# Three-stage kernel: the Mamba stage rebuilt as slots, its output product in three rounded passes, its weights loaded during the attention stage

## The diff under test

In `mamba` the phases and `ORDER` are replaced by slots: each row has eight slots for its tiles and a ninth for the turn to the next row. A tile goes through five slots: projection; transpose, scan and weighing; state and outputs; gate and split; output product. The eight output products of a row accumulate in four PSUM banks tile by tile, with `u` and the weights split for three passes. The carried state is multiplied with C weighted by the prefix decay (GpSimd), and accumulates on the inner product in PSUM, two heads apart. The scan writes where the decay was loaded. The raw input weights and their norm are loaded by `layer0`'s queue once its last query is summed, into memory (`shared`) that `layer0` used for x and its parts; the weights' block is gone, and its splits stand in the one block. The decay rows, the y loads and scaling, and the splits of the output weights move to slots.

```diff
+SHARED = 10240
...
+        x_in = sb("x_in", [P, KT, S])
+        xs = [sb(f"x{h}", [P, 2, KT, S], F32R) for h in "hl"]
...
-        x_in = sb("x_in", [P, KT, S])
-        xs = [sb(f"x{h}", [P, 2, KT, S], F32R) for h in "hl"]
+        win = shared[:, 0:KT * (2 * CONVD + HM - 2 * NS)].rearrange("p (k n) -> p k n", k=KT)
+        norm = shared[:, win.shape[1] * win.shape[2]:win.shape[1] * win.shape[2] + KT]
         qt = sb("qt", [P, QR, S])
...
+                if t == SLOTS:
+                    w.wait_ge(q_summed, last(rows - 1))
+                    e.dma_start(norm, tiles(a["norm1"]), allow_slow_non_contiguous=True).then_inc(norm_loaded.sem, 16)
+                    e.dma_start(win, wide(a["Win"])).then_inc(win_loaded.sem, 16)
...
+    PER = MI + 1
+    X, ZX, ST, Y, ACC = 0, 1, 2, 3, 4
+    LATE = S - P
+    GR = 3
...
+        sb("shared", [P, SHARED])
+        wi = [sb(f"wi{h}", [P, KT, DC + HM], F32R) for h in "hl"]
...
+        dtb_loaded, am_loaded = s.dma("dtb_loaded"), s.dma("am_loaded")
+        wi_high, wi_low, am_exp, am_ready = s.one("wi_high"), s.one("wi_low"), s.one("am_exp"), s.one("am_ready")
+        y, ri = sb("y", [P, TQ, D]), sb("ri", [P, TQ])
...
-        ORDER = "SPSPPSPPSSPSSSSSPPSSPSSSPPSSPSSSPPSSPSSASPPSSPSASSPPSPSSSSAASSASAASSAAAAAAOOAAAFFOFO"
+        SLOTS = range(-1, PER * rows + 5)
+
+        def tile_of(t):
+
+            b, m = divmod(t, PER)
+            return [(b, m)] if 0 <= b < rows and m < MI else []
...
+                def project(b, bank, column, width, summed):
+                    w.wait_ge(yt_low, b * TQ + TQ - 1)
...
+                def state(b, m):
+                    i = b * MI + m
+                    w.wait_ge(bk_ready, b)
+                    w.wait_ge(xw_ready, i)
+                    w.wait_ge(h_step, i - 1)
+                    w.wait_ge(dtT_ready, b)
+                    w.wait_ge(dl_ready, b)
+                    if m == MI - 1 and b + 1 < rows:
+                        w.wait_ge(dt_biased, b + 1)
+                    for c in range(TQ - 1):
+                        done = e.matmul(ps[:, ST, c * P:(c + 1) * P], bk[:, c, :], xw[:, c, :], start=True, stop=True)
...
+                def outputs(b, m):
+                    i = b * MI + m
+                    w.wait_ge(xp_ready, i)
+                    w.wait_ge(gm_ready, i)
+                    w.wait_ge(w_ready, i - 1)
+                    w.wait_ge(bk_ready, b)
+                    w.wait_ge(h_step, i)
+                    w.wait_ge(cp_ready, i)
+                    for c in range(TQ):
+                        for j in range(2):
+                            rows_j = slice(j * 64, (j + 1) * 64)
+                            done = e.matmul(ps[rows_j, Y, c * P:(c + 1) * P], xp[:, i % 2, c, rows_j], gm[:, i % GR, j, c * P:(c + 1) * P], start=True, stop=(c == 0))
+                        for j in range(2 if c else 0):
+                            rows_j = slice(j * 64, (j + 1) * 64)
+                            done = e.matmul(ps[rows_j, Y, c * P:(c + 1) * P], hs[:, c - 1, rows_j], cp[:, i % 2, j, (c - 1) * P:c * P], start=False, stop=True)
+                    done.then_inc(y_summed.sem, 1)
+
+                def project_out(b, m, q):
+                    i = b * MI + m
+                    w.wait_ge(wo_low, m)
+                    w.wait_ge(u_low, i)
+                    if m == 0:
+                        w.wait_ge(o_ready, (b - 1) * TQ + q)
+                        w.wait_ge(so_ready, b - 1)
+                    done = mm3(e, ps[:, ACC + q, :], [u_[:, i % 2, q * P:(q + 1) * P] for u_ in us], [w_[:, m, :] for w_ in wo], m == 0, m == MI - 1)
+                    if q == TQ - 1:
+                        done.then_inc(o_step.sem, 1)
+
+                def turn_y(b, q):
...
+                for t in SLOTS:
+                    for b, m in tile_of(t - 2):
+                        state(b, m)
+                    for b, m in tile_of(t - 1):
+                        turn_x(b, m)
+                    for b, m in tile_of(t):
+                        project_x(b, m)
+                    for b in batch_at(t, 1):
...
-                            last = e.matmul(ps[:, 5 + q % 2, :], u[:, k, q * P:(q + 1) * P], wo[:, k, :], start=(k == 0), stop=(k == MI - 1))
-                        last.then_inc(o_summed.sem, 1)
-                        if q == 0:
-                            w.wait_ge(ssq_added, b)
-                            w.wait_ge(h_step, b)
-                            for c in range(TQ):
-                                last = e.matmul(ps[:, 7, c:c + 1], ssq[:, c * P:(c + 1) * P], ones[:], start=True, stop=True)
-                            last.then_inc(so_summed.sem, 1)
-                        yield
-
-                turns(ORDER, LAGS, rows, A=prepare, F=lambda b: inner(b, [0]), P=lambda b: inner(b, range(1, MI)), S=scan, O=out)
+                        for b in made_ready(t):
...
+                        if q == 2:
+                            for b in batch_at(t, 1):
...
+                        for b, m in tile_of(t - 4):
+                            project_out(b, m, q)
+                    for b, m in tile_of(t):
+                        project_z(b, m)
+                    for b, m in tile_of(t - 2):
+                        outputs(b, m)
+                    for b in batch_at(t, 0):
+                        turn_small(b)
+                    for b in batch_at(t, 3, 1):
+                        total_squares(b)
+                    for b in made_ready(t):
+                        project(b, X, CC, P, cb_summed)
+                        w.wait_ge(h_step, b * MI - 2)
+                        w.wait_ge(dl_ready, b - 1)
+                        project(b, ST, DC, HM, dt_summed)
+                        project(b, ZX, BC, P, cb_summed)
...
+                def join(b, m):
+                    i = b * MI + m
+                    w.wait_ge(y_summed, i)
+                    w.wait_ge(u_high, i - 2)
+                    w.wait_ge(u_squared, i - 2)
+                    w.wait_ge(u_low, i - 2)
+                    e.scalar_tensor_tensor(out=u[:, i % 2, :], in0=xs[:, i % 3, :], scalar=skip[:, m:m + 1], in1=ps[:, Y, :], op0=ALU.mult, op1=ALU.add).then_inc(w_ready.sem, 1)
...
+                def split_u(b, m):
+                    i = b * MI + m
+                    w.wait_ge(u_high, i)
+                    w.wait_ge(o_step, i - 2)
+                    e.tensor_tensor(us[1][:, i % 2, :], u[:, i % 2, :], us[0][:, i % 2, :].bitcast(F32), ALU.subtract).then_inc(u_low.sem, 1)
...
+                def weigh_c(b, m, j):
+                    i = b * MI + m
+                    w.wait_ge(prefix_loaded[i % 2], i // 2)
+                    w.wait_ge(cb_ready, b, 0)
+                    e.tensor_tensor(cp[:, i % 2, j, :], ct[:, P:S], cp[:, i % 2, j, :], ALU.mult).then_inc(cp_ready.sem, 1)
...
+                for t in SLOTS:
+                    for b, m in tile_of(t - 3):
+                        gate(b, m)
+                    for b, m in tile_of(t - 1):
+                        for weigh in (weigh_state, weigh_gram, weigh_c):
+                            for j in range(2):
+                                weigh(b, m, j)
+                    for b, m in tile_of(t - 3):
+                        i = b * MI + m
...
+                def spread_rows(b, m):
                     i = b * MI + m
                     w.wait_ge(decay_stored, b)
-                    if i >= 2:
-                        w.wait_ge(l_ready, 0, 2 * (i - 2) + 1)
...
-                    i = b * MI + m
+                    w.wait_ge(y_summed, i - GR)
...
-                    for j in range(2):
-                        e.dma_start(pb[j * 64:(j + 1) * 64, m % 2, :], scratch["prefix"][b, 2 * m + j:2 * m + j + 1, :].broadcast_to([64, S])).then_inc(prefix_loaded[m % 2].sem, 16)
...
+                    w.wait_ge(y_summed, i - 2)
+                    e.dma_start(cp[:, i % 2, :, :], scratch["prefix"][b, 2 * m:2 * m + 2, P:S].unsqueeze(0).broadcast_to([P, 2, LATE])).then_inc(prefix_loaded[i % 2].sem, 16)
+
+                def load_wo(m):
+                    w.wait_ge(y_turned, m % TQ)
+                    w.wait_ge(wo_low, m - TQ)
+                    e.dma_start(y[:, m % TQ, :], wide(a["Wout"])[:, m, :]).then_inc(wo_loaded[m % TQ].sem, 16)
...
-    layer0(nc, a, scratch, rows)
-    mamba(nc, a, scratch, rows)
+    with nc.sbuf_tensor("shared", [P, SHARED], F32) as shared:
+        pass
+    layer0(nc, a, scratch, shared, rows)
+    mamba(nc, a, scratch, shared, rows)
     layer1(nc, a, scratch, out, rows)
 
...
```

More of the change, by code:

```diff
@@ L247, in sync_program, with layer0 @@
                 w.wait_ge(stored, rows - 1)
-def layer0(nc, a, scratch, rows):
+def layer0(nc, a, scratch, shared, rows):
     SLOTS = rows * KT
@@ L729, in mamba, with part @@
-        bt, ct, bk, g = sb("bt", [P, S]), sb("ct", [P, S]), sb("bk", [P, TQ, P]), sb("g", [P, S])
-        v, ex, ul = sb("v", [P, S]), sb("ex", [P, S]), sb("ul", [P, S])
+        places = iter(range(0, SHARED, S))
+        def part(*shape):
```

(184 more changed lines are left out.)

648 lines of the change are left out of this document (244 added, 404 removed).

## The program it belongs to

```python
resid = x
zxbcdt = _rms(x, norm_w) @ in_proj_w                 # 512 x 2320
z, dt = zxbcdt[..., :1024], softplus(zxbcdt[..., -16:] + dt_bias)
xBC = silu(conv4(zxbcdt[..., 1024:2304]))            # x (1024), B (128), C (128)
decay = exp(dt * -exp(A_log))                        # 16 heads of 64
# per position: h = h * decay + (dt * x) outer B;  y = h . C
u = _rms((y + D_skip * xh) * silu(z), gnorm_w)
return resid + u @ out_proj_w                        # 1024 x 512
```

## Where the time went without the edit

| | |
|---|---|
| time, median of 3 | 3461.89 us (3459.77 to 3462.15) |
| profiled execution, time / span | 3464.15 / 3462.3 us |
| granted TensorE clock, mean | 0.956 |
| TensorE busy | 3160.6 us (91%) |
| VectorE / ScalarE / GpSimd busy | 65% / 40% / 39% |
| DMA | 314.41 MB, mean 91 GB/s |

### One profiled run, no edit

How to read it: one execution, slowest core, us unless ns; L and a number is a source line. 1 busy time by engine, 2 the same in 40 slices (tenths; PEclk the granted TensorE clock), 3 DMA queues, 4 the chain that set the end, 5 groups by cost and what they waited for, 6 DMA issues and landing times. The chain is left out here.

```text
span 3462.3 us, 47208 instructions
## 1 busy us (share of the span) xinstructions
PE 3160.6 (91%) x17096; PEld 2229.8 (64%) x17096; DVE 2241.9 (65%) x3916; ACT 1388.7 (40%) x2999; POOL 1356.1 (39%) x1357
## 2 busy tenths in 40 slices
PE   8789999981899999999999999999999858999998
PEld 7645555541666766676677667667766636777775
DVE  2168989872756865775686568657756646666643
ACT  1146777752222222222232222222222237666663
POOL 0037999982433532453354235324423501111110
PEclk9989999995999999999999999999999979999999
DMA  4422333323212221222222222212212154445422
GB/s 124 120 82 90 101 100 104 105 65 111 86 57 71 71 83 60 78 76 65 71 65 87 63 73 71 80 56 72 88 64 71 54 177 129 129 150 167 136 86 96
DMA packets 197495, 314.41 MB, mean 91 GB/s; under 512 B 69504, under 2 KB 69760, under 8 KB 196752
## 3 DMA queue, kind: packets, MB, share of 16 engines
q1 hardware_dynamic: 191712, 310.58, 28.3%
q10 hardware_dynamic: 5552, 0.82, 0.2%
HBM read 233.00 MB, written 78.32 MB: 90 GB/s over the span
## 5 line engine op out<-in xcount | busy, mean ns | idle before, releaser
L91 PE MATMUL mb_ps<-mb_yh,mb_wih 128*128 128x512 f32 x1216 | 517.0, 425 | 8.9 <-ACT mb_g L934 3.8
L93 PE MATMUL mb_ps<-mb_yh,mb_wil 128*128 128x512 f32 x1216 | 483.2, 397 | 0.0
L92 PE MATMUL mb_ps<-mb_yl,mb_wih 128*128 128x512 f32 x1216 | 481.1, 396 | 0.0
L996 DVE SCALAR_TENSOR_TENSOR mb_cv<-mb_ps,mb_cw,mb_cv 128x511 f32<-128x511 f32 (+2 forms) x480 | 359.1, 748 | 180.4 <-ACT mb_cv L949 124.0
L882 PE MATMUL mb_ps<-mb_wo,mb_u 128*128 128x512 f32 x1024 | 453.3, 596 | 3.2 <-POOL mb_u L1161 3.2
L1149 POOL TENSOR_TENSOR mb_xw<-mb_xp,mb_lm 128x192 f32<-128x192 f32 x256 | 131.5, 514 | 827.0 <-DVE mb_xp L1078 827.0
L882 PEld LDWEIGHTS mb_ps<-mb_wo,mb_u 128*128 128x128 f32 x1024 | 193.9, 191 | 224.3 <-issue 216.8
L1153 POOL TENSOR_TENSOR mb_gm<-mb_lm,mb_g 128x512 f32<-128x512 f32 x256 | 328.8, 1285 | 0.0
L1073 DVE TENSOR_TENSOR_SCAN mb_lm<-mb_de,mb_ps 128x512 f32<-128x512 f32 x256 | 298.3, 1206 | 3.5 <-POOL mb_xw L1149 3.5
L1593 POOL TENSOR_TENSOR l_sc<-l_sc,l_rs 128x616 f32<-128x616 f32 x64 | 77.9, 1217 | 515.8 <-DVE l_rs L1571 515.8
L91 PEld LDWEIGHTS mb_ps<-mb_yh,mb_wih 128*128 128x128 f32 x1216 | 230.0, 189 | 73.2 <-DVE mb_cv L996 11.1
(11 more groups left out here) (213 smaller groups left out, 6541.8 us busy)
## 6 DMA issues: line engine op xcount, KB each, us to landing
mb_de<-scratch_decay SPq DMA_DIRECT2D x128, 512.0 KB
mb_pb<-scratch_prefix SPq DMA_DIRECT2D x256, 128.0 KB, 3.0
l_x_in<-in_xT SPq DMA_DIRECT2D x64, 256.0 KB, 2.6
l_xb<-in_x SPq DMA_DIRECT2D x64, 256.0 KB, 3.0
scratch_y<-l_y SPq DMA_DIRECT2D x64, 256.0 KB, 3.4
mb_y<-scratch_y SPq DMA_DIRECT2D x64, 256.0 KB, 4.2
scratch_o<-mb_o SPq DMA_DIRECT2D x64, 256.0 KB, 2.3
l_o_in<-scratch_o SPq DMA_DIRECT2D x64, 256.0 KB, 5.8
```

The lines of the kernel that those rows point to most:

```text
L91: e.matmul(out, w[0], x[0], start=start, stop=False)
L92: e.matmul(out, w[0], x[1], start=False, stop=False)
L93: return e.matmul(out, w[1], x[0], start=False, stop=stop)
L996: e.scalar_tensor_tensor(out=cv[:, ring, n:S], in0=ps[:, bank, 0:S - n], scalar=cw[:, j, k:k + 1], in1=cv[:, ring, n:S], op0=ALU.mult, op1 ...
```

## On the chip

Faster: a run takes 1.6% less time than it did.

The changed kernel takes 3406.96 us (median of 4 runs, 3403.82 to 3411.21) against 3460.83 us of the kernel before in the same comparison: ratio 0.9844, 95% interval 0.983 to 0.9859, 54 us faster. Forecast were 3325 us in a range of 3265 to 3410. The time lies just inside the range and the direction is right, but the gain is 54 us where 137 were forecast. Counted at 2%, a kernel 1.6% faster is "the same", to which the prediction had given 0.02.

What follows compares the result with a forecast made beforehand. The prediction took TensorE to bound the kernel between about 870 and 2780 us. From 3462 us it took 92 (output product), 25 (waits) and 25 (start), and added 5 (drain): 3325 us, range 3265 to 3410.

Steps and rivals of the forecast that it cites:

- output product in three rounded passes: Mamba output projection on TensorE: 0.70 us a product instead of 0.88 in plain f32, 92 us less for 512 products.
- waits in the slots: TensorE's waits at the carried state and smaller ones can largely go: 3 us a row, 48 in all, 25 counted.
- start: Start of the Mamba stage: weights already in place, y loads begin near 807 us, splits delay first projection; about 25 us gained.
- drain: Drain of the five slots: costs perhaps 5 us.
- every product has about a whole slot for its operands: TensorE products in the slots: operands have about a whole slot to be ready, so waits can largely go; 25 us counted.
- The strongest way to the other side: Strict slot order lets scan, weighing, carry, output chain stand: 144 us per microsecond, two end at 3613 us; slower given 0.08.
- The turn of the row: Turn of a batch: chain for dt, B and C is short of time, so only 25 of 48 us are taken.

Runs made afterwards that it cites:

- the kernel without the stall: Changed kernel with the next row's y asked for ahead of the spread of the decay rows in the SyncE queue; 3272.77 us, ratio to before 0.9445.

## Afterwards

### Why the prediction was wrong about the gain

The forecast was 3462 - 92 (output product in three rounded passes) - 25 (waits in the slots) - 25 (start) + 5 (drain) = 3325 us. The measured time was 3407 us.

- **The main cause of the missing gain is a stall that the new order made: ScalarE's scaling of the next row's y stood ahead of the silu of x and z, and waited, 11.4 us in the slot looked at, for a load that the queue issued only near the end of the slot.** TensorE's transposes stood about 6 us a row behind it, and the clock fell: in the stall looked at, 0.52 of full speed was granted in the 5 us that hold most of it and 0.80 in the next five, and the products behind it ran at the lower of TensorE's two levels (1.2 GHz, where the upper is 2.4) for some 2.6 us. With the load asked for one step earlier in the queue the kernel took 3272.8 us, with the scaling put behind the silus 3274.7 us. The stall cost 134 us, 8.9 us a row: 5.3 idle and 3.6 at the lower clock, of which some 2.3 stand right behind the stall and the rest at the turn to the next row, where the low clock went with the stall for a reason that is not shown. Without it the kernel is 5.5% faster than before, for 1.6% with it.
- The step that failed was "every product has about a whole slot for its operands". It was said of the tile's own chain (scan, weighing, carry, output), and holds there: in the row looked at, the slots behind the stall follow each other at 11.37 us, with TensorE never waiting between them. It was not asked of the work for the next row that the orders of ScalarE and of the queue interleave. The strongest way to the other side was a chain that stands in each slot, one microsecond on 144 slots. What came was nine microseconds in one slot of nine, and not from a chain of the tile at all.
- The output product was mis-sized: 92 us forecast, at 0.18 us a product. The slots show 0.157 (11.37 us against 12.00 with the plain product), 81 us for 512. With the three passes put back to one plain f32 product the kernel takes 60 us more where the stall is removed, since at the turn to the next row a faster product only lengthens TensorE's wait for the next row's chain (3.38 us a turn for 2.24). With the stall in place it takes 53 us more: there the faster product also meets the low clock at nine of eleven turns, where the plain product meets it at none. The price of plain f32 had been taken as busy time over count, the price of the passes as the step between starts; the slots put both in one currency.
- The turn of the row was named as short of time and it is: with the stall gone 4.5 us a row of idle time are left, nearly all there, for 5.5 (118.89 x (1 - 1144.11/1200)) in the kernel before. So the 25 us for waits were too many as idle time. But the row of the kernel without the stall has 8.7 us less busy time than the kernel before (113.4 to 104.7), of which the product explains 8 x 0.63 = 5.0. Of the other 3.6 about 3 fit the clock: the kernel before was granted 0.97 from 1200 to 2400 us, with a stretch at the lower level in each row that costs 2.9 us, and the kernel without the stall 1.00. That gain was not in the sum; it is read from the traces and was not tried alone.
- The start was right in sum, 26.7 us in the trace for 25, but not in its reason: with the load put back at the head of the Mamba stage only 10 us were lost. More than a third of the gain comes from the single block.
- The drain was forecast as 5 us of loss, and the stage's end gained 21.3 us. The kernel before ends with the whole output product of the last row, while the slots have it done tile by tile. That is read from the two traces and was not tried alone.
- That 3407 us lies inside the range is luck: a stall of 134 us that nobody had priced was made up in part by gains that were not in the sum, the clock in the rows and the 26 us between a drain that lost 5 and one that gained 21.

The tail of the kernel before (stretch, its length, busy us of TensorE, weight loads, VectorE, ScalarE and GpSimd, granted clock, DMA share, GB/s):

```profile
2740.00:2765.00 25.00, 17.82 (x74) 11.34 (x74) 9.62 (x22) 2.40 (x4) 10.97 (x10) 0.66 0.03 10
```

Between 2740 and 2765 us TensorE waits 7.2 of 25 us and is granted 0.66 of its clock, and the output product, begun at 2755, runs to 2786. The changed kernel is busy for 39.9 to 40.0 us in each 40 us from 2620 to 2700, and only then it waits, 10.8 of 32 us:

```profile
2700.00:2732.00 32.00, 21.23 (x161) 16.56 (x159) 9.98 (x20) 6.70 (x13) 17.60 (x15) 0.96 0.13 46
```

### What to carry to other kernels

When work for the next row is woven into a pipeline of slots, follow every wait of an in-order engine that does not belong to the tile: ask when its load is issued, what the queue waits for ahead of it, and what stands behind it on the waiting engine. Put such work behind whatever the bound engine needs, or its load ahead of any wait; either alone was worth 4% here. A stall of a few microseconds on TensorE is to be priced with the slower products that follow it, here 2.3 us right behind a stall of 6.3, and the price of a shorter product is to be read from the period of a slot, and counted only in the slots that it bounds.

### What the hardware showed beyond that

The VectorE split of u, with the same shape each time, took from 671 to 1829 ns (median 1686) in the changed kernel; it reads two operands from SBUF while GpSimd works on products beside it. The group on VectorE (durations min/median/max):

```profile
L1068 DVE TENSOR_TENSOR mb_usl<-shared,mb_ush x128: 671/1686/1829, 881.5 to 2720.5; 128x512 fp32r<-128x512 f32 x128
```

GpSimd's weighing of the state went from a mean of 514 ns [the kernel before, L1149] to 854 ns. The Trainium skill, "SBUF — State Buffer", section "Who interferes with whom", says that a VectorE instruction with two SBUF inputs contends with a GpSimd one that reads SBUF. The trace agrees: 30 of the 128 splits have no GpSimd instruction beside them, and each of these took 0.67 or 0.68 us, while the 95 that have one beside them for nine tenths of their time or more took 0.71 to 1.72 us, median 1.71. No run here took the overlap away, so the cause is not shown by an experiment. It cost little on the path: TensorE waited for this split twice, 2.7 us in all.

The fall of the clock was the larger surprise: 5.97 us without a product are followed by passes that last 0.63 us and start 0.43 us apart, for 0.40 and 0.23 before. A wait of 2.05 us at the turn was followed by the low clock at nine of eleven turns of the changed kernel between 1200 and 2400 us (0.86 granted from 1434 to 1446 us), at none of eleven once the load of the next row's y was asked for one step earlier, and at three where ScalarE's scaling of it stood behind the silus, so a short wait does not lower it every time. The Trainium skill, "TensorE: Matmul & The Clock Gate", section "What's actually happening", knows two states, 1.2 and 2.4 GHz; the steps of 0.43 and 0.23 us agree.
